# Where 49 adding DMAs are issued in a four-layer graph network

### What is the reference?

```python
h = relu(layernorm(x)); x = x + concat(h, segment_max(h[dst], src)) @ W.T + b            # 1
h = relu(layernorm(x)); x = x + segment_sum(mlp_with_batchnorm(h[src], h[dst]), dst)      # 2
h = relu(layernorm(x)); m = h[src] @ W1 + h[src] * h[dst] @ W2                            # 3
x = x + normalise(leaky(segment_sum(m * norm[src] * norm[dst], dst) + h @ W1))
h = relu(layernorm(x)); agg = segment_sum(h[src] * coef, dst)                             # 4
x = x + relu(agg @ W1 + b1) @ W2 + b2
```

### What does the change do?

The numbers of adds at the three places change, the last ten get a loop of their own behind the third layer's last gather, and the wait for all of them moves from before the last layer's first gather to before its first scatter.

```diff
-        EARLY_MAPS, EARLY_ADDS = 8, 16
+        EARLY_MAPS, EARLY_ADDS, LATE_ADDS = 8, 12, 10
...
-            run_steps(CHUNKS, [(0, found), (4, lambda c: add_constant(pool, c) if c >= EARLY_ADDS else None)])
+            run_steps(CHUNKS, [(0, found), (4, lambda c: add_constant(pool, c) if EARLY_ADDS <= c < WIDE_BLOCKS - LATE_ADDS else None)])
+            for c in range(WIDE_BLOCKS - LATE_ADDS, WIDE_BLOCKS):
+                add_constant(pool, c)
...
                 wait(pool, l3_ready, c + 1)
+                if c == 0:
+                    pool.wait_ge(constant_added, 16 * WIDE_BLOCKS)
...
             pool.wait_ge(ends3_stored, 1)
-            pool.wait_ge(constant_added, 16 * WIDE_BLOCKS)
```

### Where does the old version spend its time?

One profiled execution on the slowest core, in us unless ns is written; L12 is line 12 of the kernel. 1 busy time (PEld: TensorE's weight loads), 2 busy tenths in 40 slices (PEclk: granted clock), 3 DMA queues, 4 the chain that ended last, 5 costly groups with the idle time before them and its releaser, 6 DMA issues. The chain is left out here.

```text
span 2979.5 us, 41728 instructions
## 1 busy us (share of the span) xinstructions
PE 1848.7 (62%) x9549; PEld 1398.0 (47%) x9549; DVE 2207.4 (74%) x8785; ACT 1867.1 (63%) x5877; POOL 2171.9 (73%) x2020
## 2 busy tenths in 40 slices
PE   2768999876664666666666667345666654444453
PEld 1546766666664544544545442224555542222231
DVE  7998888876664999999999997676877764333332
ACT  1557999876663788887887887325766763222221
POOL 6775777788888777777777776756666637777776
PEclk9778999998987787887877878556878776555556
DMA  3768999766665788878887769983499983222222
GB/s 122 242 218 276 299 301 304 212 99 91 89 90 74 223 234 229 243 219 245 229 238 230 233 219 196 250 279 81 114 211 221 222 200 101 82 87 84 85 84 61
DMA packets 382387, 544.97 MB, mean 183 GB/s; under 512 B 66603, under 2 KB 195425, under 8 KB 377940
## 3 DMA queue, kind: packets, MB, share of 16 engines
q1 hardware_dynamic: 288382, 388.81, 42.7%
q0 software_dynamic: 93760, 153.49, 25.1%
HBM read 259.57 MB, written 284.10 MB: 182 GB/s over the span
## 5 line engine op out<-in xcount | busy, mean ns | idle before, releaser
L1224 POOL DMA_INDIRECT rows_ab<-state,src_row_t x392 | 399.2, 1018 | 226.8 <-issue 111.0
L773 POOL DMA_INDIRECT state<-rows_ab,end_t x196 | 305.7, 1560 | 59.8 <-issue 55.8
L245 DVE BATCH_NORM_STATS2 ne_stat<-rows_ab 128x6 f32<-128x128 f32 x392 | 85.3, 280 | 347.2 <-DMA rows_ab<-state,src_row_t 347.2
L942 PEld LDWEIGHTS bank<-m1w,feat_a 128*128 128x128 f32 x1568 | 235.4, 225 | 156.0 <-ACT feat_a L897 99.1
L942 PE MATMUL bank<-m1w,feat_a 128*128 128x128 f32 x1568 | 252.4, 313 | 83.6 <-ACT feat_a L897 73.8
L691 POOL DMA_INDIRECT src_row_t<-row_of,src_t x196 | 220.5, 1125 | 85.1 <-issue 65.5
L268 ACT ACTIVATE ne_small<-ne_small,eps_col 128x4 f32<-128x4 f32 (+1 forms) x147 | 43.4, 296 | 354.2 <-DVE ne_small L263 354.2
L969 POOL DMA_INDIRECT rows_o<-state,src_t x196 | 199.0, 1016 | 82.5 <-issue 48.9
L284 ACT ACTIVATE na_h<-xin,nd_small 128x128 f32<-128x128 f32 x528 | 233.5, 615 | 37.4 <-DVE nd_small L277 37.4
L606 POOL DMA_INDIRECT hidden<-e_rows,idx_t x196 | 195.4, 997 | 79.8 <-issue 59.5
L682 POOL DMA_INDIRECT row_of<-end_rows,end_t x196 | 204.8, 1045 | 59.7 <-issue 59.4
(11 more groups left out here) (246 smaller groups left out, 6644.1 us busy)
## 6 DMA issues: line engine op xcount, KB each, us to landing
state<-rows_o SPq DMA_DIRECT2D x244, 260.0 KB, 3.9
state<-xin SPq DMA_DIRECT2D x195, 256.0 KB
out_x<-xin SPq DMA_DIRECT2D x195, 256.0 KB
rows_ab<-state SPq DMA_DIRECT2D x131, 260.0 KB, 4.5
xin<-in_x SPq DMA_DIRECT2D x131, 256.0 KB, 4.7
out_x<-rows_ab POOLq DMA_DIRECT2D x32, 1024.0 KB
mask<-mask_line SPq DMA_DIRECT2D x196, 128.0 KB, 4.0
xin<-state SPq DMA_DIRECT2D x98, 256.0 KB, 2.7
```

The source lines that it names most:

```text
L245: last = v.bn_stats(self.stat[0:parts, t % 4, at * G + g, :], rows[0:parts, g, 0:P])
L773: pool.indirect_dma_start(out=state, out_offset=index_of(end_t[:, 0, :], c, g), in_=messages[c % 4][:, g, :], in_offset=None, compute_op=A ...
L942: last = nc.tensor.matmul(banks[2 + b % 2][0:n, g * P:(g + 1) * P], feat_a[:, b % 2, g * P:g * P + n], W["m1w"][:, :], start=True, stop=True)
L1224: pool.indirect_dma_start(out=rows_ab[:, s, g, 0:width], out_offset=None, in_=source, in_offset=index_of(src_row_t[:, :], c, g), bounds_ch ...
```

### How long did it take before?

| what | value |
|---|---|
| median of 3 runs | 2973.53 us (2971.62 to 2979.16) |
| the profiled execution, its own time | 2981.33 us |
| its span | 2979.5 us |
| GpSimd (POOL) busy | 2171.9 us, 73% |
| VectorE (DVE) busy | 2207.4 us, 74% |
| ScalarE (ACT) busy | 1867.1 us, 63% |
| TensorE (PE) busy | 1848.7 us, 62% |
| early adds issued (L824) | 16, from 1803.5 to 1812.5 us |
| adds in the third layer issued (L833) | 33, from 2167.4 us to the last ones at 2411 to 2416 us |
| mean traffic | 183 GB/s |

### What was expected?

The prediction took the DMA engines, not a compute engine, as the limit where the adding DMAs act. Its terms summed as 2973.5 - 13 - 1 + 7 = 2966.5 us, range 2951 to 2981.

### What happened to the run time?

Run time stayed within half a per cent, up by 0.21%.

| what | before | after |
|---|---|---|
| median | 2976.64 us (18 runs) | 2982.76 us (18 runs) |
| ratio to before, 95% interval | 1 | 1.0021 (1.0013 to 1.0030) |
| span of the profiled execution | 2979.5 us | 2983.5 us |

The change made the kernel 0.2% slower. The time was 1.8 us above the top of the range.

A forecast was written before the change was run, and what follows sets the result against it.

The forecast's parts named there:

- Four adds fewer early: Second layer's sum stage: full-DMA stretch ends some 40 us sooner, about 11 chunks at 2.15 instead of 3.6 us; 13 us gained.
- One step with an add fewer in the third layer's loop: Third layer's loop: 27 steps carry an add instead of 28; 1 us gained.
- The tail behind the third layer's last gather, with ten adds queued there instead of five: Third layer's end: 57 us of DMA time queued instead of 29 delays last store and last layer's first gather; 7 us lost.
- Moving the wait for all adds from the last layer's first gather to its first scatter: Last layer's start: gains nothing of itself, only keeps the longer tail from costing more.
- The strongest way to slower: Third layer's last store takes 15 us, first gathers stand 10 us behind adds: 22 us lost against 10 gained, 2985 us.

### Why was the prediction wrong?

The main cause of the measured time is the burst of ten adding DMAs behind the third layer's last gather. Each adds 1 MB into the output; together they keep the DMA engines full for over 50 us, and a 256 KB store of edge rows issued among them took 37.7 us. In the middle of the burst (2425 to 2450 us) the two queues took turns packet by packet, 697 of GpSimd's to 709 of SyncE's, but the adds' packets were of 7.2 KB and the stores' of 0.5 KB, so the stores got 0.35 of 5.4 MB. The layer keeps its finished rows in four slots, and a slot is free only when its store has landed, so VectorE stood 12.0 and then 8.0 us before it could write the rows of later chunks, and the last layer started 19.7 us later after the last chunk's statistics than before. With 12 early adds and the others left as they were (the last five behind the last gather), the kernel took 2966.3 us against 2977.3 for the kernel before; with 16 early adds and the burst of ten it took 2992.5; with the ten left out of the changed kernel 2964.1 against its 2982.8.

The prediction started from 2973.5 us, the median of three runs, where 18 runs of the same kernel give 2976.6; 3 us of the miss are that. The forecast change was -7 us, and the measured one +6.1.

Step by step:

- **Four adds fewer early: 13 us forecast.** The size was right, the working behind it was not. The sum stage ended 14.7 us sooner, and this cut alone, with its four adds going into the loop instead, was worth 11 us, a ratio of 0.9968 (0.9955 to 0.9980). The prediction spread the adds over the stretch up to 1960 us, at 3.6 us a chunk, and had eleven chunks go faster. The stage's first transpose started only at 1880.2 us, and from 1900 us, with the adds drained, its chunks took 2.2 us each (44 in 98.3 us). The gain lay where the stage starts: its first loads of masks in the chain of waits took 17.03 and 8.35 us before and 4.10 and 4.17 us after. That the two sums agree is partly luck. The Trainium skill, page "DMA: Bandwidth & Descriptors", section "Issuing engines are not separate DMA queues", says that transfers started by different engines run on the same 16 DMA engines and interleave; the trace agrees, since such a load of masks, issued by SyncE, took 17.03 us beside GpSimd's adds and 4.10 us once they had drained.
- **One step with an add fewer in the third layer's loop: 1 us forecast.** Too small to be seen. The stretch from the sum stage's last transposes to the statistics of the third layer's last chunk took 418.9 us before and 418.8 after. In two other executions with the same adds up to the last gather, with the wait put back and with the late adds left out, it took 415.2 and 411.6 us, so single profiles differ here by more than the term.
- **The tail behind the third layer's last gather, with ten adds queued there instead of five: 7 us lost forecast, 19.7 measured.** This is the step that failed. The prediction had the place, the cause (a store among adds) and the amount of work (57 us in the queue) right, and it mis-sized what that costs, in two ways. It took for one store under load 15 us, a duration measured on a load in the loop, where one add is issued a step; behind ten issued in 9 us it took 37.7 us. And it looked at the wrong store. It priced the layer's last store, which took 2.56 us as before. The stores that counted were earlier ones that hold the row slots. With five adds the same one-for-one turns were there (637 and 636 packets from 2417 to 2440 us in the kernel before, a store of up to 19.8 us), but the adds had drained by 2445 us and no slot was wanted before its store had landed.
- **Moving the wait for all adds from the last layer's first gather to its first scatter: nothing forecast.** Right. With the wait put back before the first gather the ratio was 1.0021 (1.0010 to 1.0033), that of the change. The forecast that it keeps the longer tail from costing more was not borne out: the tail cost all the same, through the stores.
- **The strongest way to slower**, the store taking the full 15 us and the next gathers standing 10 us behind the adds, was priced at 22 us of loss against 10 of gain. Measured it was 20 of loss against 15 of gain, and the loss came through the slots and not in this way. The profiled spans sum to it: -14.7 - 0.1 + 19.7 - 0.9 gives the +4.0 us of the profiled executions; the medians differ by 6.1 us.

What was not weighed is what the adds cost where they had been. Against the changed kernel without its ten late adds (2964.1 us), ten more adds cost about 2 us when the 37 keep their old places, one a step and five behind the last gather (a rough number: 2.2 us by the medians, 6.7 by the profiled executions), 18.7 us as a burst behind the last gather, and 29 us among the last layer's first gathers. These three numbers say where the expected gain went. The last ten steps of the third layer had been taking their adds at little cost, and the change moved those into the one stretch where the transfers around them are on the path that sets the end.

### What carries over to other kernels?

Of the places tried here, background transfers were cheapest one at a time in the steps of a long loop, even at a DMA share of 0.99. The short tail of a layer, its latency exposed, is a bad place for a burst, even if nothing waits for the burst itself. Ask which small transfers will be issued behind it, how large their packets are beside those of the burst, and which buffers they hold: a ring of four slots turned a slow store into a stall four steps later. A change of several parts is best run part by part; here one part alone gained 11 us and the whole lost 6.

### What did the runs show of the hardware?

- Stores of 256 KB on SyncE's queue, issued behind ten adding DMAs of 1 MB each on GpSimd's queue, landed after 37.7 us (burst, 12 early adds), 37.6 us (the same with the wait put back) and 37.2 us (burst, 16 early adds); without the late adds the longest from 2370 us on took 3.6 us. The Trainium skill, page "DMA: Bandwidth & Descriptors", section "Queues, rings and completion order", says that each DMA engine takes turns between the queues that have work, a whole packet at a time. The trace agrees: from 2425 to 2450 us the queues moved 697 and 709 packets, and with 16 early adds 697 and 697. The turns were even in packets and not in bytes, 5.00 MB to 0.35 MB.
- Gathers issued on the same queue as the adds fare no better: with two adds behind each of the last layer's first five gather steps, one gather took 21.8 us to land, where one in the third layer ahead of its first add, at 2135 us of the kernel before, took 2.5 us.
- From 2440 to 2450 us of the changed kernel no engine but VectorE ran, that one for 1.4 of 10 us, while the DMA share was 1.02 at 212 GB/s: idle engines beside full DMA engines are the sign of this loss.
